# One kernel, four edits: zeros by transfer, late stores awaited elsewhere, outputs moved, two gather waits dropped

## The chip, the cores and the metric

The kernel runs on one core of a Trainium2 chip. The metric is the time on the device in microseconds; a kernel's time is the median of several runs. TensorE (PE in the rows, PEld its weight loads), VectorE (DVE), ScalarE (ACT), GpSimd (POOL) and SyncE (SP, which here only issues transfers) each work through a list of instructions of their own and wait for one another by semaphores.

## The reference

A graph convolution, a layer norm around it, and a mixture of eight experts with a shared one, all in float32, over 3125 nodes of 256 features and 50000 edges sorted by their target node. What matters here:

```
xn    = layernorm(x)
h     = xn @ W_lin1 * z                  # per node, the table that the edges read
w     = silu(edge_attr_8 @ fc_w0) @ fc_w1          # per edge
mid   = products of w, h[src] and edge_attr_4      # per edge, 8 planes of 64
y     = segment_sum(mid, dst)            # per node, 512 sums
xnew  = x + c_s * s + c_x * (y @ W_lin2 * z)
xn2   = layernorm(xnew)
out   = xnew + shared_ffn(xn2) + sum of the two best experts of 8 (xn2 @ Wr), weighted
```

## The kernel before

The nodes are padded to 25 tiles of 128 in five groups of five tiles. The edges are padded to 98 steps of 512; a step is four columns (c) of 128 edges, one edge to a partition. There are four blocks, each ended by a barrier of all engines; within a block each engine has its own list.

**Node block** (0 to some 59 us). SP loads x group by group and the tables (L222 to L270). VectorE normalises (`normalize`, L314 to L338; L333 and L335 write the normalised row), scales z (L341 to L344; ScalarE and so TensorE wait for that) and finds the span of target nodes of each step (L347 to L349), which SP stores (L247) and loads back for all partitions (L252). GpSimd fills constants and the accumulator `y_sb`, 52 blocks of 64 nodes in SBUF (L293), and later adds x to the base rows (L303). SP's order is: x, tables, weights, span store, counting in the groups of x (L249, L250: VectorE waits for that count), span load, mix weights, base stores.

**Edge block** (some 59 to 830 us). For step t, GpSimd gathers h[src] for four columns into ring buffer t mod 4 (L731); TensorE makes the hidden layer (L1061, `hidden`), the weights per edge (L1070, `radial`, into psW) and, after the products, the sums per target by matmuls with one-hot matrices (L1082, L1086, `segment`, into psY); ScalarE makes silu and the scaled one-hots (L752, L762); VectorE, in this order for step j, adds the sums of step j-2 to `y_sb` (`add_y`, L908, two halves), builds the one-hot of step j+1 (`one_hot`, L880) and forms the products of step j (`products`, L893, L895, L897). `add_y` waits for `seg_done`, which TensorE's segment of that step raises at its last matmul. Beside it, finished node tiles are mixed, normalised and stored, two tiles (p) at a time, with SP's `store_rows`, `rows_stored`, `store_cols`, `cols_stored` (L636 to L664); the last three tiles are p = LAST, after the last step (L697 to L712).

GpSimd's waits ahead of the gathers of step t (L724 to L729): the first column waits until the products of step t-4, which read that buffer, are complete; the second also until the one-hot of step t-2 is made; the third until the first two product instructions of step t-3 are done.

**Shared block** (830 to some 979 us): the shared expert and the routing. VectorE starts with four low weight parts (L1583), then `shift` (routing logits). SP loads rows and columns that the edge block stored.

**Routed block** (to the end). Some 29 tiles of 256 tokens, each of one expert. TensorE makes, slice f by slice f of the 1024 hidden units (eight), the up product of tile s (L1363) and the down product of tile s-1 (L1973). GpSimd gathers rows (L1701) and adds finished rows into the output in memory (L1782, one transfer after the other has landed). VectorE splits gelu results (L1881, L1885) and, in `output` (L1888), copies the indices (L1895), adds the bias and scales the rows; it waits for `ob_free`, which GpSimd raises as adds land. Before, `output` for the tile of two before stands behind slice 0 of a tile's VectorE work.

Times of single lines of this paragraph are in the rows further down. The functions follow.

Of the kernel before, what the change touches and what calls it, by code (L numbers as in the profile page):

```python
# [7 lines left out]
ALU = mybir.AluOpType  # L8
# [53 lines left out]
def gnn_moe_kernel(nc, x, src_t, dst_t, dst_w, sh_t, ele_t, z_t, w_sc0, w_sc1, w_l0, w_l1, fc0, fc1, w_20, w_21,  # L62
# [12 lines left out]
    with ExitStack() as whole:  # L75
# [22 lines left out]
        w_in, whi_done, wlo_done = (whole.enter_context(nc.semaphore(n)) for n in ("w_in", "whi_done", "wlo_done"))  # L98
# [44 lines left out]
def node_block(nc, v):  # L143
# [7 lines left out]
    src_sb, dst_all, w0, fc_w = v["src_sb"], v["dst_all"], v["w0"], v["fc_w"]  # L151
    assert NG % 2 == 1

    with ExitStack() as ctx:
# [56 lines left out]
        span_done = sem("span_done")  # L211
# [11 lines left out]
        def _(sp):  # L223
# [21 lines left out]

            sp.wait_ge(span_done, 1)
# [23 lines left out]
            sp.wait_ge(tab_in, 48)  # L270

        @block.gpsimd
        def _(pool):
# [19 lines left out]
            link(pool.memset(y_sb[:], 0.0))  # L293
# [202 lines left out]
def edge_block(nc, v):  # L496
# [9 lines left out]
    h_out, base_out = v["h_out"], v["base_out"]  # L506
# [13 lines left out]
    with ExitStack() as ctx:  # L520
# [87 lines left out]
        def _(sp):  # L608
# [27 lines left out]
            def store_rows(r, p):  # L636
# [5 lines left out]
                xnew, xn = place(p)  # L642
                for src, dst in ((xnew, xnew_d), (xn, xn_d)):
                    sp.dma_start(dst[0:NPAD, :].rearrange("(t p) f -> p t f", p=P)[:, at(first, n), :], src[:, 0:n, :]
                                 ).then_inc(rows_out, 16)

            def rows_stored(r, p):
                sp.wait_ge(rows_out, 32 * (r * (LAST + 1) + p + 1))
                sp.sem_inc(rows_free, 1)

            def store_cols(r, p):
# [4 lines left out]
                sp.sem_inc(u_go, 1)  # L656
                for h, part in enumerate((xhi, xlo)):
                    sp.dma_start(xT_d[h, :, :, at(first, n * P)], part[:, :, 0:n * P].bitcast(F32)).then_inc(cols_out, 16)

            def cols_stored(r, p):  # L660
                sp.wait_ge(cols_out, 32 * (r * (LAST + 1) + p + 1))
# [53 lines left out]
        def _(pool):  # L715
# [1350 lines left out]
```

## Time and profile before

| | |
|---|---|
| median of 3 runs | 1378.46 us (1373.87 to 1385.23) |
| profiled execution | 1370.54 us, span 1368.6 us, mean granted clock 0.90 |
| TensorE busy | 1162.8 us (85%) |
| VectorE busy | 769.0 us (56%) |
| ScalarE busy | 726.6 us (53%) |
| GpSimd busy | 656.8 us (48%) |
| edge gathers L731 | 392, 375.4 us busy |

Busy times count execution alone, not waits. A row of the timeline gives the start, the length, the engine, the line and the operation with output and inputs, and in brackets how long the engine sat idle before it and what released it.
### The profile page before, as it was taken

Reading aid. Unit: us, or ns where it says so; the run is one execution under the profiler, and the core shown is the slowest. Engines: PE = TensorE matmul, PEld = TensorE weight load, DVE = VectorE, ACT = ScalarE, POOL = GpSimd, SP = SyncE. Lnnn points to the kernel's source line nnn. Section 1 sums busy time; section 2 is a strip of 40 time slices with the busy share of each in tenths; the row PEclk is TensorE's granted clock in tenths of the full one; section 3 lists DMA queues with packets and bytes.
Section 4 is the critical chain, followed back from the end, with each engine's and each line's share of the span. In section 5 each row is a group of like instructions: output and inputs, shape, how many; then the busy total and the mean of one; then the engine's idle time right before and its main releaser. Section 6 shows DMA issues by size and latency. Waiting matters only on the chain. (4 is left out here: it accounts for less than half of the span.)

```text
span 1368.6 us, 31648 instructions
## 1 busy us (share of the span) xinstructions
PE 1162.8 (85%) x8904; PEld 1002.0 (73%) x8904; DVE 769.0 (56%) x1951; ACT 726.6 (53%) x2357; POOL 656.8 (48%) x695
## 2 busy tenths in 40 slices
PE   4668888798888788887898878999799999999975
PEld 3446666576666566665675667999799999999975
DVE  7734555565554545555464576645366666676643
ACT  3635766575765655665666665456244444444421
POOL 6565554555454545454544510455235555555542
PEclk9869998888898988987879897999899999999997
DMA  6552323423333333333333336233324344443222
GB/s 192 169 161 78 107 83 100 115 82 113 98 99 97 111 96 104 105 90 102 109 89 95 108 114 201 78 91 102 99 67 103 68 87 105 101 105 75 46 40 23
DMA packets 86655, 137.18 MB, mean 100 GB/s; under 512 B 14894, under 2 KB 65390, under 8 KB 86448
## 3 DMA queue, kind: packets, MB, share of 16 engines
q0 software_dynamic: 31840, 67.39, 20.5%
q1 hardware_dynamic: 50816, 65.44, 14.8%
q10 hardware_dynamic: 3920, 3.41, 0.8%
q8 instruction: 36, 0.59, 0.2%
q14 instruction: 43, 0.35, 0.1%
HBM read 99.48 MB, written 30.95 MB: 95 GB/s over the span
## 5 line engine op out<-in xcount | busy, mean ns | idle before, releaser
L731 POOL DMA_INDIRECT x_wlo<-h_tab,src_sb x392 | 375.4, 958 | 360.0 <-DVE hot L880 140.2
L762 ACT ACTIVATE hots<-hot,sh_all 128x64 f32<-128x64 f32 x1568 | 384.0, 336 | 0.4 <-issue 0.4
L1086 PE MATMUL psY<-prod,hots 128*64 128x128 f32 x2352 | 340.9, 309 | 13.0 <-issue 12.3
L1086 PEld LDWEIGHTS psY<-prod,hots 128*64 128x64 f32 x2352 | 310.5, 159 | 25.9 <-issue 25.7
L1082 PE MATMUL psY<-prod,hots 128*64 128x256 f32 x784 | 272.1, 471 | 5.4 <-issue 5.2
L908 DVE SCALAR_TENSOR_TENSOR y_sb<-psY,mask,y_sb 128x256 f32 x196 | 85.6, 477 | 253.4 <-remote 219.6
L1837 ACT ACTIVATE q_hf<-q_psA,x_b 128x256 f32<-128x256 f32 x232 | 109.9, 474 | 201.9 <-PE q_psA L1363 189.6
L1070 PE MATMUL psW<-fc_w,hid 64*128 64x256 f32 x784 | 153.9, 449 | 67.3 <-issue 50.4
L1782 POOL DMA_INDIRECT out_rows<-q_ob,q_index x58 | 118.3, 2039 | 138.0 <-issue 88.6
L752 ACT ACTIVATE hid<-psE 128x256 f32<-128x256 f32 x98 | 37.2, 380 | 276.2 <-remote 127.9
L1070 PEld LDWEIGHTS psW<-fc_w,hid 64*128 64x128 f32 x784 | 83.2, 204 | 129.0 <-issue 91.2
L1973 PE MATMUL q_psB<-x_whi,q_hhi 128*128 128x256 f32 x464 | 133.8, 288 | 9.4 <-DVE q_hlo L1885 9.3
L1363 PE MATMUL q_psA<-q_xhi,x_whi 128*128 x464 | 133.2, 287 | 7.2 <-DVE q_xlo L1875 6.9
L893 DVE TENSOR_TENSOR prod<-psW,x_wlo 128x768 f32<-128x768 f32 x98 | 93.5, 954 | 71.3 <-PE psW L1070 28.0
L1363 PE MATMUL q_psA<-q_xlo,x_whi 128*128 x464 | 131.9, 284 | 0.0
L1363 PE MATMUL q_psA<-q_xhi,x_wlo 128*128 x464 | 131.4, 283 | 0.0
L1973 PE MATMUL q_psB<-x_wlo,q_hhi 128*128 128x256 f32 x464 | 131.1, 283 | 0.0
L1973 PE MATMUL q_psB<-x_whi,q_hlo 128*128 128x256 f32 x464 | 130.6, 281 | 0.0
L1082 PEld LDWEIGHTS psY<-prod,hots 128*64 128x64 f32 x784 | 95.8, 156 | 44.7 <-issue 44.2
L1973 PEld LDWEIGHTS q_psB<-x_whi,q_hhi 128*128 128x128 f32 x464 | 88.2, 190 | 10.1 <-DVE q_hlo L1885 9.2
L1363 PEld LDWEIGHTS q_psA<-q_xhi,x_whi 128*128 128x128 f32 x464 | 88.5, 191 | 9.5 <-issue 9.4
L1885 DVE TENSOR_TENSOR q_hlo<-q_hf,q_hhi 128x256 fp32r<-128x256 f32 x232 | 93.8, 414 | 0.0
(239 smaller groups left out, 2238.3 us busy)
## 6 DMA issues: line engine op xcount, KB each, us to landing
x_raw<-in_w SPq DMA_DIRECT2D x18, 1024.0 KB
x_wlo<-h_tab,src_sb POOLq DMA_INDIRECT x392
u_y<-y_sb SPq DMA_DIRECT2D x11, 512.0 KB
x_sb<-in_x SPq DMA_DIRECT2D x5, 640.0 KB, 5.9
h_tab<-x_raw ACTq DMA_DIRECT2D x5, 640.0 KB, 3.4
base_d<-s_sb SPq DMA_DIRECT2D x5, 640.0 KB, 3.7
cols_hi<-xT_d SPq DMA_DIRECT2D x5, 640.0 KB, 4.3
cols_lo<-xT_d SPq DMA_DIRECT2D x5, 640.0 KB, 5.6
```

What stands on the lines that cost most here:

```text
L731: pool.indirect_dma_start(out=rows[t % RING][:, c, :, :].rearrange("p a u -> p (a u)"), out_offset=None, in_=h_tab, in_offset=bass.Indirec ...
L762: ins = nc.scalar.activation(hots[p][:, c, n, :], hot[p][:, c, :], ACT.Copy, scale=sh_all[:, at(j), c, n:n + 1].rearrange("p o n -> p (o n)"))
L893: nc.vector.tensor_tensor(out_p[:, :, 0:3, :], w[:, :, 2:3, :].to_broadcast([P, C, 3, MUL]), x[:, :, 1:4, :], ALU.mult)
L908: ins = nc.vector.scalar_tensor_tensor(out=acc, in0=psY[p][:, 0:FEAT], scalar=mask[:, half, at(j)], in1=acc, op0=ALU.mult, op1=ALU.add)
L1070: ins = nc.tensor.matmul(psW[:, c, :, :], hid[p][part, P * (c % 2):P * (c % 2) + P], fc_w[part, :, :], start=True, stop=True)
L1082: nc.tensor.matmul(psY[p][0:SPAN, 0:FEAT], hots[p][:, c, 0, :], prod[p][:, c, 0:4, :].rearrange("p a u -> p (a u)"), start=(c == 0), stop= ...
L1086: ins = nc.tensor.matmul(side[:, k::3 - k, :][:, 0:2, :], hots[p][:, c, k + 1, :], prod[p][:, c, 4::k + 1, :][:, 0:2, :], start=(c == 0 an ...
L1363: ins = nc.tensor.matmul(ps, w1_part(w, k, f), x(k), start=(n == 0), stop=(n == len(terms) - 1))
L1782: pool.indirect_dma_start(out=out, out_offset=bass.IndirectOffsetOnAxis(ap=index[m][:], axis=0), in_=ob[m][:], in_offset=None, compute_op= ...
L1837: nc.scalar.activation(hf[f][:], psA[f % 4][:, 0:TOK], ACT.Gelu, bias=b1_sb[:, e + 1, f:f + 1]).then_inc(gelu_done, 1)
L1885: nc.vector.tensor_tensor(hlo[:, f, :], hf[f][:], hhi[:, f, :].bitcast(F32), ALU.subtract).then_inc(hlo_done, 1)
L1973: ins = nc.tensor.matmul(psB[:, at(side), m, :].rearrange("p o f -> p (o f)"), a[:, f, P * m:P * m + P], w2_part(w, f), start=(f == 0 and ...
```

## The change

Four edits, in the four blocks.

- Node block: GpSimd zeros 18 of the 52 blocks of `y_sb`; SP copies 17 of them twice, SBUF to SBUF, 2.2 MB each, issued ahead of the span store, and waits for both at the block's end.
- Edge block: the gathers of a step's four columns wait only for the products of the step that used the buffer.
- Edge and shared block: SP no longer waits for the landing of the last rows and columns in the edge block. The shared block's SP, GpSimd, ScalarE (at their starts) and VectorE (ahead of `shift`) wait for it.
- Routed block: VectorE's `output` moves from behind slice 0 to behind slice 4 of a tile; with the last expert it stays at slice 0 for the second tile and moves from slice 1 to slice 7 for further ones. The last output has buffers of its own and does not wait for `ob_free`. GpSimd's list follows: the last gather stands behind the adds of the fourth tile from the end.

```diff
+    ZERO = (BLOCKS + 2) // 3
...
+            sp.wait_ge(pool_step, 11)
+            for i in range(2):
+                first = BLOCKS + 2 - ZERO * (i + 1)
+                sp.dma_start(y_sb[:, first:first + ZERO, :], y_sb[:, 0:ZERO, :]).then_inc(y_zero, 16)
             sp.wait_ge(span_done, 1)
             sp.dma_start(span_d, span[:]).then_inc(span_out, 16)
...
             sp.wait_ge(tab_in, 48)
+            sp.wait_ge(y_zero, 32)
...
-            link(pool.memset(y_sb[:], 0.0))
+            link(pool.memset(y_sb[:, 0:BLOCKS + 2 - 2 * ZERO, :], 0.0))
...
+                landing = end_out if isinstance(p, int) and p == LAST else rows_out
                 for src, dst in ((xnew, xnew_d), (xn, xn_d)):
...
-                                 ).then_inc(rows_out, 16)
+                                 ).then_inc(landing, 16)
...
+            sp.sem_inc(end_out, 64)
+            v["rounds"].append(R)
             with sp.Fori(0, R) as r:
                 e_load(r, 2, 0)
+                sp.wait_ge(end_out, 64 * r + 64)
+                sp.sem_inc(u_go, 1)
...
-                for p in range(ITERS - 2, LAST + 1):
-                    store_rows(r, p)
-                    rows_stored(r, p)
-                    store_cols(r, p)
-                    cols_stored(r, p)
+                store_rows(r, ITERS - 2)
+                rows_stored(r, ITERS - 2)
+                store_cols(r, ITERS - 2)
+                cols_stored(r, ITERS - 2)
+                store_rows(r, LAST)
+                sp.sem_inc(rows_free, 1)
+                store_cols(r, LAST)
+                sp.sem_inc(cols_free, 1)
...
                         if c == 0:
                             pool.wait_ge(prod_done, (r * T + max(t, RING - 1)) * 2 + 2)
-                        if c == 1 and t >= RING - 2:
-                            pool.wait_ge(hot_done, r * T + t - RING + 3)
-                        if c == 2:
-                            pool.wait_ge(prod_done, (r * T + t) * 2 + 3)
                         pool.sem_inc(gather_turn, 1)
...
+            sp.wait_ge(v["end_out"], v["rounds"][0] * 64 + 64)
+            sp.sem_inc(v["end_stored"], 1)
...
+            pool.wait_ge(v["end_stored"], 1)
...
             act.sem_inc(gelu_done, 4)
+            act.wait_ge(v["end_stored"], 1)
...
             for n in range(4):
                 low_weights(n)
+            dve.wait_ge(v["end_stored"], 1)
             shift()
...
-            with pool.Fori(1, all_but_three) as d:
+            with pool.Fori(1, all_but_four) as d:
...
+            for d in range(4):
+                landed(all_but_four + (d - 1), 1)
+                add(all_but_four + d, 0, d == 3)
+                landed(all_but_four + d, 0)
+                add(all_but_four + d, 1, d == 3)
+                if d == 0:
+                    rows_of(within(all_but_four + 4, TILES + 1))
...
-                dve.wait_ge(ob_free, s * SUB + SUB)
+                if not last:
+                    dve.wait_ge(ob_free, s * SUB + SUB)
...
-                    if f == 0 and done is not None:
+                    if f == turn and done is not None:
                         output(*done)
-                    if f == 1 and early is not None:
-                        output(*early)
                     if f == FC - 1 and late is not None:
                         output(*late)
...
+                     None if last else split_w1, late=(within(first + 2), e) if last else None,
+                     turn=0 if last else 4)
                 dve.sem_inc(begun, 1)
                 further(dve, n, first, lambda s, e=e, last=last:
-                        tile(s, e, None if last else (s, e), early=(within(s + 1, TILES), e) if last else None))
-            output(first + n + 1, EXPERTS - 1)
+                        tile(s, e, None if last else (s, e), late=(within(s + 1, TILES), e) if last else None))
+            output(first + n + 1, EXPERTS - 1, True)
```

## Rows read from the trace of the kernel before

**Rows 1.** Table of stretches: busy us (instructions) per engine, granted clock, DMA share, GB/s.
```profile
9.00:22.00 13.00, 3.31 (x10) 2.37 (x11) 12.24 (x21) 0.77 (x2) 6.93 (x1) 1.00 0.94 305
400.00:500.00 100.00, 83.58 (x646) 64.29 (x647) 54.11 (x110) 62.83 (x242) 48.28 (x50) 0.85 0.32 95
980.00:1369.00 389.00, 351.91 (x2904) 348.39 (x2902) 226.95 (x724) 156.95 (x318) 186.03 (x174) 0.96 0.37 79
```

**Rows 2.** Line L908 by itself: duration, first and last start, what ended idle time before it.
```profile
L908 DVE SCALAR_TENSOR_TENSOR y_sb<-psY,mask,y_sb x196: 468/475/485, 93.2 to 807.5; 128x256 f32 x196
...
  remote: 219.6, 38
```

**Rows 3.** Timeline from 119 to 136: VectorE, GpSimd, TensorE; start, length, [idle before <- releaser].
```profile
120.50 0.87 DVE L908 SCALAR_TENSOR_TENSOR y_sb<-psY,mask,y_sb 128x256 f32 x2 [6.37 <-remote]
121.29 0.41 DVE L880 TENSOR_TENSOR hot<-iota_row,key 128x256 f32<-128x256 f32 x1
...
123.09 0.95 DVE L897 TENSOR_TENSOR prod<-psW,x_wlo 128x768 f32<-128x768 f32 x1
...
134.10 0.88 DVE L908 SCALAR_TENSOR_TENSOR y_sb<-psY,mask,y_sb 128x256 f32 x2 [6.41 <-remote]
...
122.51 0.95 POOL L731 DMA_INDIRECT x_wlo<-h_tab,src_sb  x1 [3.61 <-DVE hot L880]
...
131.53 0.95 POOL L731 DMA_INDIRECT x_wlo<-h_tab,src_sb  x1 [0.30 <-issue]
...
128.73 0.93 PE L1086 MATMUL psY<-prod,hots 128*64 128x128 f32 x7
```

**Rows 4.** The same timeline from 400 to 416: VectorE, GpSimd, TensorE.
```profile
404.04 0.95 DVE L897 TENSOR_TENSOR prod<-psW,x_wlo 128x768 f32<-128x768 f32 x1
...
415.26 0.88 DVE L908 SCALAR_TENSOR_TENSOR y_sb<-psY,mask,y_sb 128x256 f32 x2 [6.62 <-remote]
...
412.48 0.95 POOL L731 DMA_INDIRECT x_wlo<-h_tab,src_sb  x1 [0.30 <-issue]
...
408.01 0.93 PE L1086 MATMUL psY<-prod,hots 128*64 128x128 f32 x7
```

**Rows 5.** Line L731, the edge gathers, by itself: who waited for it (us, times).
```profile
  DVE prod L893: 7.6, 2
```

**Rows 6.** Timeline of the first 25 us: GpSimd, VectorE, SP, ScalarE.
```profile
4.74 11.19 POOL L293 MEMSET y_sb<- 128x13312 f32 x1
...
9.07 6.91 DVE L333 TENSOR_SCALAR xn<-x_sb,mv,rstd 128x64 f32<-128x64 f32 x1
...
20.70 1.73 DVE L319 BATCH_NORM_STATS2 stats<-x_sb 128x6 f32 x5 [0.69 <-SPq L250]
...
16.12 0.63 SPq L243 DMA_DIRECT2D w<-in_fc  x2
...
24.39 0.30 ACT L402 ACTIVATE root<-mv,eps 128x5 f32<-128x5 f32 x1
```

**Rows 7.** Timeline from 815 to 833: VectorE and SP at the end of the edge block.
```profile
823.61 0.96 DVE L978 TENSOR_TENSOR u_xlo<-u_xT,u_xhi 128x768 fp32r<-128x768 f32 x1 [5.34 <-ACT u_xhi L800]
830.13 2.50 DVE L1583 TENSOR_TENSOR x_wlo<-x_raw,x_whi 128x512 fp32r<-128x512 f32 x4 [5.56 <-PEq L520]
...
826.04 0.61 SPq L658 DMA_DIRECT2D xT_d<-u_xlo  x1
```

**Rows 8.** SP's waits from 810 to 835: us in total, times, longest.
```profile
SPq L662 <- DMA xT_d<-u_xlo: 4.4, 2, 2.5
```

**Rows 9.** Groups by line from 940 to 1369: busy us, mean ns, idle before by releaser.
```profile
L1895 DVE COPY q_index<-x_meta_all 128x1 int32 x58 | 8.6, 148 | 108.9 <-issue 70.7 <-POOLq L1789 38.1
```

**Rows 10.** Timeline of GpSimd at the end: the last adds into the output.
```profile
1351.53 1.55 POOL L1782 DMA_INDIRECT out_rows<-q_ob,q_index  x1 [4.43 <-issue]
1357.62 1.55 POOL L1782 DMA_INDIRECT out_rows<-q_ob,q_index  x1 [4.55 <-DVE q_ob L1900]
1362.26 1.55 POOL L1782 DMA_INDIRECT out_rows<-q_ob,q_index  x1 [3.09 <-DMA out_rows<-q_ob,q_index]
```

More of the change, by code:

```diff
@@ L96, in gnn_moe_kernel @@
         cols_lo = keep("cols_lo", [P, KC, SH], F32R)
-        w_in, whi_done, wlo_done = (whole.enter_context(nc.semaphore(n)) for n in ("w_in", "whi_done", "wlo_done"))
+        w_in, whi_done, wlo_done, end_out, end_stored = (whole.enter_context(nc.semaphore(n)) for n in (
+            "w_in", "whi_done", "wlo_done", "end_out", "end_stored"))
+        rounds = []
         with ExitStack() as graph:
@@ L210, in node_block @@
         pool_step, dve_step = sem("pool_step"), sem("dve_step")
-        span_done = sem("span_done")
+        span_done, y_zero = sem("span_done"), sem("y_zero")
         passed = sem("passed")
@@ L656, in store_cols @@
                 sp.sem_inc(u_go, 1)
+                landing = end_out if isinstance(p, int) and p == LAST else cols_out
                 for h, part in enumerate((xhi, xlo)):
-                    sp.dma_start(xT_d[h, :, :, at(first, n * P)], part[:, :, 0:n * P].bitcast(F32)).then_inc(cols_out, 16)
+                    sp.dma_start(xT_d[h, :, :, at(first, n * P)], part[:, :, 0:n * P].bitcast(F32)).then_inc(landing, 16)
             def cols_stored(r, p):
-                sp.wait_ge(cols_out, 32 * (r * (LAST + 1) + p + 1))
+                sp.wait_ge(cols_out, 32 * (r * LAST + p + 1))
                 sp.sem_inc(cols_free, 1)
@@ L1729, in routed_block @@
         ob = [sb(f"q_ob{m}", [P, FEAT]) for m in range(SUB)]
+        end_index = [sb(f"q_end_index{m}", [P, 1], I32) for m in range(SUB)]
+        end_ob = [sb(f"q_end_ob{m}", [P, FEAT]) for m in range(SUB)]
+        end_biased = sb("q_end_biased", [P, SUB, FEAT])
         psA = [pb(f"q_psA{i}") for i in range(4)]
@@ L1776, in _, with add @@
             pool.sem_inc(ob_free, 3 * SUB)
-            def add(d, m):
+            def add(d, m, last=False):
                 pool.wait_ge(ob_done, d * SUB + m + 1 + 2 * SUB)
@@ L1782, in add @@
                 pool.indirect_dma_start(
-                    out=out, out_offset=bass.IndirectOffsetOnAxis(ap=index[m][:], axis=0),
-                    in_=ob[m][:], in_offset=None, compute_op=ALU.add).then_inc(added, 16)
+                    out=out, out_offset=bass.IndirectOffsetOnAxis(ap=(end_index if last else index)[m][:], axis=0),
+                    in_=(end_ob if last else ob)[m][:], in_offset=None, compute_op=ALU.add).then_inc(added, 16)
             def landed(d, m):
@@ L1886, in low, with output @@
                                         ).then_inc(hlo_done, 1)
-            def output(s, e):
+            def output(s, e, last=False):
                 side = dve.snap(s % 2)
+                rows_out = end_biased if last else biased
                 done = within(s - 2)
-                dve.wait_ge(ob_free, s * SUB + SUB)
+                if not last:
+                    dve.wait_ge(ob_free, s * SUB + SUB)
                 dve.wait_ge(down_done, s + 1)
                 for m in range(SUB):
-                    nc.vector.tensor_copy(index[m][:], meta_all[:, at(done), m, 0:1].rearrange("p o c -> p (o c)"))
-                    nc.vector.tensor_tensor(biased[:, m, :], psB[:, at(side), m, :].rearrange("p o f -> p (o f)"),
+                    nc.vector.tensor_copy((end_index if last else index)[m][:], meta_all[:, at(done), m, 0:1].rearrange("p o c -> p (o c)"))
+                    nc.vector.tensor_tensor(rows_out[:, m, :], psB[:, at(side), m, :].rearrange("p o f -> p (o f)"),
                                             b2_sb[:, e + 1, :], ALU.add).then_inc(biased_done, 1)
@@ L1899, in output, with tile @@
                     dve.wait_ge(biased_done, s * SUB + m + 1)
-                    nc.vector.tensor_scalar(ob[m][:], biased[:, m, :],
+                    nc.vector.tensor_scalar((end_ob if last else ob)[m][:], rows_out[:, m, :],
                                             meta_all[:, at(done), m, 1:2].rearrange("p o c -> p (o c)").bitcast(F32),
                                             None, ALU.mult).then_inc(ob_done, 1)
-            def tile(s, e, done=None, after=None, early=None, late=None):
+            def tile(s, e, done=None, after=None, late=None, turn=4):
                 high(s, 0)
```

20 lines of the change are left out of this document (7 added, 13 removed).

## The prediction, made before the changed kernel was seen

> **What bounds the kernel now.** I read the table of stretches first. In the edge stage, of which one stretch of 100 us stands for seven alike, TensorE is busy 84 of 100 us, VectorE 54 and GpSimd 48, at a granted clock of 0.85 on average (2.4 GHz in some 70% of it, 1.2 in the rest); in the routed stage TensorE is busy 352 of 389 us [rows 1]. So the routed stage has at most 37 us to give, and the edge stage holds engines that take turns at waiting. Its steps end in the adds of the edge sums, L908, two for each of 98 steps, from 93.2 to 807.5: 7.3 us a step. VectorE sat idle 219.6 us in 38 places ahead of them, 5.8 us each, until something that the profile calls remote [rows 2].
>
> The timeline of such a place shows what that is [rows 3]. The add of a step starts at 120.50, the products of that turn end at 124.04 (123.09 + 0.95), and the segment matmuls that use them end at 129.66 (128.73 + 0.93). The add that needs these starts at 134.10, 4.4 us late. What runs in between is a burst of eight gathers on GpSimd, the first at 122.51, the last from 131.53 to 132.48; 1.6 us behind it the update arrives. A second, later place is alike [rows 4]: segment done at 408.94, gathers until 413.43, add at 415.26, 1.8 us behind. I read this as: while gathers follow each other without a gap, TensorE's signals come late or not at all until the burst and its transfers are over. It is a reading of the times; the profile names no cause. By it the end of the burst, not TensorE's work, decides when two steps are over; the first place spends 13.6 us on them (120.50 to 134.10).
>
> **The change, part by part.** The sum is made against the profiled execution: 1370.5 us, span 1368.6. It lies 7.9 us under the median of the runs (1378.5), so 7.9 is added at the end.
>
> **Edge gathers.** Two waits per step go. Before, the second gather of a step waits for a one-hot (L880), the third for the first products of the step after the one whose rows it overwrites; afterwards all four go as soon as the products of four steps before are complete. The 392 gathers stay, and GpSimd needs 1.26 us for each in a run (0.95 and a gap of 0.30). What is late next is the start of a burst. Before, it opens 2.0 us after the add (122.51 against 120.50), right behind the one-hot. Afterwards the three gathers that waited there have gone in the burst before; the next are released only by the whole products, at 124.04, and GpSimd starts 0.8 us behind what releases it (121.29 + 0.41, then 122.51): at 124.85. The eight then stand without a gap, 8 x 1.26 - 0.30 = 9.8 us, to 134.6; with 1.6 us more the update comes at 136.2 instead of 134.0: **+2.1 us for two steps.** In the second place the products end at 404.99, the burst runs from 405.8 to 415.6, the add starts at 417.4 instead of 415.26: +2.1 again. For 38 places that is +80; the first burst of the stage, which no products hold back, grows by three gathers, +3.8. The upper end of this mechanism is +84.
> What takes from it: the segment matmuls end 4.8 us after the burst's new start in the first place, in the second only 3.1 (408.94 against 405.8). Where a signal that early still gets through, the cycle takes three steps: 4.4 us from add to burst, 12 x 1.26 - 0.30, and 1.8 us, 21.0 us or 7.0 a step, against 7.3 now: nothing lost. I take 30 of the 38 places as still held, nearer to the first row, since the update of the second was held before as well: **+63**. Below, the bound is the gain from rows that land earlier, at most the 7.6 us that VectorE waited for gathered rows [rows 5], unless cycles grow to four steps (a rival).
>
> A rule of the Trainium skill speaks against this reading. "SBUF — State Buffer", section Who interferes with whom, says that DMA never contends with a compute engine, and that the port pair which GpSimd shares is shared with VectorE alone. By that rule TensorE's results would not be held up by gathers; the rows show results that come only with the burst's end. What the rule would make of the time is the first rival.
>
> **Zeros of the edge sums.** The memset of y_sb takes 11.19 us, 4.74 to 15.93, for 52 blocks; 18 of them take 3.87, to 8.6. VectorE's first normalisation, L333 at 9.07, takes 6.91 us and ends with the memset, so group 0's rows come some 6.4 us earlier [rows 6]; that is the upper bound. Group 1 gives less. Its statistics start at 20.70, in SP's order behind the span store, and SP issues until 16.75 (16.12 + 0.63) and now has two more transfers. At 0.3 to 0.6 us each (that row: two in 0.63) the statistics start about 18.6; with their 1.73 us and 0.6 for mean and hand-over (an estimate) the root can go at 21.0. It stood at 24.39 behind group 0's evictions, which move up by 6.4. **-3.4**; bounds -6.4 and +2. The two transfers move 4.5 MB behind the tables; at the 305 GB/s of the stretch of such loads [rows 1] they take 15 us. The span store and its table wait behind them; what covers it is that the table is read only when VectorE makes the keys at the block's end, and that the base stores behind it in SP's order wait for GpSimd's sums anyway.
>
> **Last columns.** SP issues the last columns without the wait for the last rows, and leaves the block without a wait for either. The low columns are done at 824.57 (823.61 + 0.96); the second store is issued at 826.04 to 826.65, and its landing waited for 2.5 us, to 829.15 [rows 7, 8]. From there to VectorE's first instruction of the shared stage, at 830.13, it is 1.0 us. Afterwards both stores (1.3 us) start at 824.7, and the stage at 827.0: **-3.1**; bounds 0 and -4. Behind the new wait, on VectorE, stands the routing shift, after four low weights of 2.50 us in all; the columns land at about 826.0 + 2.5 = 828.5, and VectorE comes there at 829.5. If that cover is gone, the landing's lateness counts, 1 us or so.
>
> **Routed outputs.** The output of a tile moves four of eight slices later in VectorE's order. VectorE sat idle 108.9 us ahead of the 58 index copies that open 29 outputs, 3.8 a tile [rows 9], waiting for buffers that the adds into the output free, one add behind the other. Much of that wait passes meanwhile; but TensorE, which fills this stage, idles 37 us in all. Adds start 2 to 4 us later relative to TensorE, and at the end they are the chain: their starts are 6.1 us apart where VectorE's output lies between (1351.53, 1357.62) and 4.6 where it doesn't (1357.62, 1362.26) [rows 10]. The last output no longer waits for buffers, so one such step loses 1.5 us. The last gather moves behind an add; GpSimd runs it while that add lands. **0**; bounds -8 and +5.
>
> Sum: 1370.5 + 63 - 3.4 - 3.1 + 0 = 1427; with 7.9, **1435 us**.
>
> **Rivals.**
> First: the bursts hold nothing up, and the late updates have a cause that stays (where the skill's rule leads). For it: the profile writes remote and names no gather. Against: the 1.6 and 1.8 us in both places. Then the gathers' new order costs nothing and up to 7.6 us come back: 1378.5 - 6.5 = 1372, down to 1364; **1370**.
> Second, on the other side: the later burst leaves TensorE alone for 4.4 us instead of 2.0 after an add, signals pass, and cycles run over four steps: 4.4 + 16 x 1.26 - 0.30 + 1.8 = 26.1 us, 6.5 a step against 7.3, over 98 steps -75; **1297** if all do, 1335 if half do. It decides once most updates pass at 3 to 5 us into a burst. Against it: the two updates above were held.
> Third: the bursts break into fours, and a third of the places still pay: 1372 + 25 = **1397**.
> Fourth: the zero transfers hold the span table past its use, and the first part is +2 instead of -3.4; it moves any of these by 5.
>
> **How the numbers follow.** The forecast (1415 to 1460 on its own) has 0.50, the third rival 0.12, the first 0.21, the second 0.13, what lies between 0.04. A measurement of this kernel can tell about 1% from no change, 14 us: 1365 to 1392. Slower by over 1%: the forecast and most of the third, 0.61; within 1%: most of the first and parts of the others, 0.19; faster: the second and the first's low end, 0.20. The range takes in the first's middle, and +84 with the loss bounds of the rest: 1362 to 1462.
>
> **What would show it.** Right: the gathers of a cycle stand eight in a row, the first 4.4 us after an add; L908 waits some 38 times for 7 us and more, to the end of a burst; the adds take 55 to 85 us more from first to last; L333's first row takes a fraction of 6.91 us; the shared stage follows the low columns within 2.5 us. Wrong: adds that start in the middle of a burst, or as many steps in less time.

## The result, and the profile after

The changed kernel is slower: 1428.5 us (median of 10 runs, 1419.7 to 1440.0) against 1384.0 of the kernel before in as many runs (1373.9 to 1392.5); ratio 1.034, 95% interval 1.030 to 1.038. Ratios, here and below, compare only executions in the faster of the two states in which a kernel's executions fall, so they can differ by some tenths of a per cent from the quotient of the medians (here 1.032). The forecast was 1435 in a range of 1362 to 1462. The profiled executions, at span 1417.0 against 1368.6, differ by 48.4 us, and the traces put that in these stretches:

| stretch | before | after | difference |
|---|---|---|---|
| start to the first edge gather | 63.3 | 65.7 | +2.4 |
| first gather to first add (L908, now L921) | 29.9 | 34.1 | +4.2 |
| first add to last add | 714.3 | 758.4 | +44.1 |
| last add to VectorE's first instruction of the shared stage | 22.6 | 19.4 | -3.2 |
| from there to TensorE's first transpose of the routed stage | 149.5 | 149.6 | +0.1 |
| from there to the end | 388.9 | 389.8 | +0.9 |

TensorE's granted clock over the edge stage is 0.85 before and 0.86 after, so the loss there is not one of the clock.

Line L921 of the changed kernel by itself (duration, first and last start, what ended the idle time before it), where [rows 2] show L908: 41 places now wait for remote, 6.6 us each instead of 5.8.

```profile
L921 DVE SCALAR_TENSOR_TENSOR y_sb<-psY,mask,y_sb x196: 471/476/486, 99.8 to 858.2; 128x256 f32 x196
...
  remote: 271.1, 41
```

A place as forecast, in the timeline of VectorE, GpSimd and TensorE (start, length, engine, line), where [rows 4] show one of before. The release comes at 431.79, the products are complete at 436.40 and 440.18 (only the second is shown), the burst opens at 437.21, 0.8 us behind the first of them, eight gathers run to 446.98. The segment matmuls have been done since 442.03 (440.83 + 1.20), and the add comes at 448.89, 1.9 us behind the burst: two steps in 17.1 us. The working of the forecast gave 17.0 for such a place.

```profile
431.79 0.87 DVE L921 SCALAR_TENSOR_TENSOR y_sb<-psY,mask,y_sb 128x256 f32 x2 [5.43 <-remote]
...
439.23 0.95 DVE L910 TENSOR_TENSOR prod<-psW,x_wlo 128x768 f32<-128x768 f32 x1
448.89 0.87 DVE L921 SCALAR_TENSOR_TENSOR y_sb<-psY,mask,y_sb 128x256 f32 x2 [8.72 <-remote]
...
437.21 0.95 POOL L744 DMA_INDIRECT x_wlo<-h_tab,src_sb  x1 [5.31 <-DVE prod L910]
...
446.02 0.96 POOL L744 DMA_INDIRECT x_wlo<-h_tab,src_sb  x1 [0.30 <-issue]
...
440.83 1.20 PE L1099 MATMUL psY<-prod,hots 128*64 128x128 f32 x7
```

A place of another kind, 290 us earlier. The segment ends at 155.50, 6.0 us into a burst of eight (149.54 to 159.49), and the add starts at 156.82, in the middle of it: the signal got through, 1.3 us late. Two steps take 15.0 us there (from the add at 148.66 to the one at 163.63, not shown), where [rows 3] had 13.6.

```profile
156.82 0.88 DVE L921 SCALAR_TENSOR_TENSOR y_sb<-psY,mask,y_sb 128x256 f32 x2 [3.48 <-PE psY L1099]
...
149.54 1.14 POOL L744 DMA_INDIRECT x_wlo<-h_tab,src_sb  x1 [4.81 <-DVE prod L910]
...
158.54 0.95 POOL L744 DMA_INDIRECT x_wlo<-h_tab,src_sb  x1 [0.30 <-issue]
...
154.49 1.01 PE L1099 MATMUL psY<-prod,hots 128*64 128x128 f32 x7
```

The traces show two more things about these places. They record when each semaphore was raised. Of TensorE's updates in the edge stage that can be matched with the instruction that raised them, 94 of 276 came over 1 us behind its end in the kernel before, and 124 of 287 in the changed one; of VectorE's (411 and 436) and ScalarE's (166 and 156) not one did. So, as far as they can be matched, it is TensorE's signals alone that come late, and they are late for ScalarE too, which waits for remote ahead of silu (first row below, of the changed kernel's groups by line: busy us, mean ns, idle before by releaser). And TensorE itself stands still there, ahead of matmuls that wait for nothing that the profile shows (`issue`, second row for one of its lines): 102.7 us in all its lines in the edge stage before, 114.2 after, 0 in those runs below in which no signal is held. The profile models the ends of matmuls; that the results were ready is read from the matmuls that TensorE started behind them.

```profile
L765 ACT ACTIVATE hid<-psE 128x256 f32<-128x256 f32 x98 | 37.1, 379 | 321.7 <-remote 255.4
L1099 PE MATMUL psY<-prod,hots 128*64 128x128 f32 x2352 | 354.0, 306 | 58.9 <-issue 57.1
```

The node block, where [rows 6] show before, in the timeline of GpSimd, VectorE and ScalarE. The memset takes 3.94 us, the normalisation of group 0 is no longer held (0.31 us for 6.91), the root of group 1 goes at 21.64 instead of 24.39. But ScalarE waits 4.05 us, until 37.39, for the first store of h_tab, which was issued at 25.26 (not shown). Behind that stands the root of group 3, and VectorE waits 4.64 us for it.

```profile
4.76 3.94 POOL L301 MEMSET y_sb<- 128x4608 f32 x1
...
10.05 0.31 DVE L341 TENSOR_SCALAR xn<-x_sb,mv,rstd 128x64 f32<-128x64 f32 x1
...
39.45 0.19 DVE L335 RECIPROCAL rstd<-root 128x5 f32<-128x5 f32 x1 [4.64 <-ACT root L410]
...
21.64 0.30 ACT L410 ACTIVATE root<-mv,eps 128x5 f32<-128x5 f32 x1 [2.25 <-DVE mv L332]
...
37.39 0.47 ACT L427 ACTIVATE x_raw<-node_psH,zi 128x256 f32<-128x256 f32 x1 [4.05 <-DMA h_tab<-x_raw]
```

What the store landed behind is in the table of stretches (columns as in [rows 1]): from 20 to 32 the DMA engines are full, at 427 GB/s, with the zeros.

```profile
20.00:32.00 12.00, 9.28 (x45) 7.09 (x46) 10.55 (x40) 9.01 (x26) 6.99 (x15) 1.00 1.04 427
```

SP's waits in that block show that the span store, too, landed behind them (us, times, longest). That wait cost nothing visible: SP waits another 13.4 us for GpSimd's sums behind it, and VectorE waits nowhere for the span.

```profile
SPq L259 <- DMA span_d<-span: 17.5, 1, 17.5
SPq L274 <- POOL s_sb L311: 13.4, 3, 6.7
```

The end of the edge block, for [rows 7], in the timeline of VectorE and SP. The low columns are done at 875.26, the second store goes at 875.95, and the shared stage starts at 877.56, 2.3 us behind the low columns instead of 5.6.

```profile
874.30 0.96 DVE L991 TENSOR_TENSOR u_xlo<-u_xT,u_xhi 128x768 fp32r<-128x768 f32 x1 [5.34 <-ACT u_xhi L813]
877.56 2.50 DVE L1600 TENSOR_TENSOR x_wlo<-x_raw,x_whi 128x512 fp32r<-128x512 f32 x4 [2.30 <-PEq L528]
...
875.95 0.61 SPq L668 DMA_DIRECT2D xT_d<-u_xlo  x1
```

SP's waits there, for [rows 8]: the landing is now awaited in the shared block.

```profile
SPq L1458 <- DMA xT_d<-u_xlo: 1.5, 1, 1.5
```

The routed stage, for [rows 9]: the groups of the index copies (busy us, mean ns, idle before by releaser). VectorE's wait ahead of the copies falls from 108.9 to 18 us.

```profile
L1920 DVE COPY q_index<-x_meta_all 128x1 int32 x56 | 8.0, 144 | 15.0 <-issue 9.4 <-POOLq L1810 5.5
...
L1920 DVE COPY q_end_index<-x_meta_all 128x1 int32 x2 | 0.3, 150 | 3.0 <-PE q_psB L1997 3.0
```

GpSimd's last adds in the timeline, for [rows 10]: the last output's first add follows the one before it after 4.7 us. But the last of them starts 13.2 us behind TensorE's last matmul (1397.64), where it was 10.5 before (1351.75; neither matmul is shown). TensorE's part of the stage is 1.6 us shorter, and the stage is 0.9 us longer in all.

```profile
1395.30 1.55 POOL L1803 DMA_INDIRECT out_rows<-q_ob,q_index  x1 [5.44 <-DVE q_ob L1925]
1401.35 1.55 POOL L1803 DMA_INDIRECT out_rows<-q_ob,q_index  x1 [4.50 <-issue]
1406.08 1.55 POOL L1803 DMA_INDIRECT out_rows<-q_end_ob,q_end_index  x1 [3.19 <-DMA out_rows<-q_ob,q_index]
1410.87 1.55 POOL L1803 DMA_INDIRECT out_rows<-q_end_ob,q_end_index  x1 [3.24 <-DMA out_rows<-q_end_ob,q_end_index]
```

### The profile page after: what moved, and what is told of

Its sections match the earlier page's. It is cut to its first block and busy times, and to the rows that moved or that the text cites. A ratio compares the mean times of both kernels' runs of the same rounds, so it can differ in the third digit from the quotient of the medians.

```text
span 1417.0 us, 31556 instructions
## 1 busy us (share of the span) xinstructions
PE 1178.0 (83%) x8904; PEld 999.9 (71%) x8904; DVE 769.8 (54%) x1951; ACT 725.9 (51%) x2357; POOL 636.1 (45%) x695
## 3 DMA queue, kind: packets, MB, share of 16 engines
q1 hardware_dynamic: 51104, 69.90, 14.8%
## 5 line engine op out<-in xcount | busy, mean ns | idle before, releaser
L744 POOL DMA_INDIRECT x_wlo<-h_tab,src_sb x392 | 380.4, 970 | 399.2 <-DVE prod L910 285.6
L1099 PE MATMUL psY<-prod,hots 128*64 128x128 f32 x2352 | 354.0, 306 | 58.9 <-issue 57.1
L1099 PEld LDWEIGHTS psY<-prod,hots 128*64 128x64 f32 x2352 | 304.3, 156 | 92.3 <-issue 91.7
L921 DVE SCALAR_TENSOR_TENSOR y_sb<-psY,mask,y_sb 128x256 f32 x196 | 85.5, 477 | 290.5 <-remote 271.1
L1083 PE MATMUL psW<-fc_w,hid 64*128 64x256 f32 x784 | 142.2, 466 | 59.4 <-DVE prod L910 39.8
L1803 POOL DMA_INDIRECT out_rows<-q_ob,q_index x56 | 91.3, 1630 | 155.6 <-issue 90.7
L1095 PEld LDWEIGHTS psY<-prod,hots 128*64 128x64 f32 x784 | 95.9, 154 | 70.5 <-issue 70.0
L906 DVE TENSOR_TENSOR prod<-psW,x_wlo 128x768 f32<-128x768 f32 x98 | 93.6, 955 | 85.7 <-remote 46.0
L1904 DVE CAST q_hhi<-q_hf 128x256 fp32r<-128x256 f32 x232 | 70.3, 304 | 118.3 <-ACT q_hf L1860 114.9
L910 DVE TENSOR_TENSOR prod<-psW,x_wlo 128x768 f32<-128x768 f32 x98 | 92.8, 947 | 0.0
```

What stands on the lines that cost most here:

```text
L744: pool.indirect_dma_start(out=rows[t % RING][:, c, :, :].rearrange("p a u -> p (a u)"), out_offset=None, in_=h_tab, in_offset=bass.Indirec ...
L906: nc.vector.tensor_tensor(out_p[:, :, 0:3, :], w[:, :, 2:3, :].to_broadcast([P, C, 3, MUL]), x[:, :, 1:4, :], ALU.mult)
L910: nc.vector.tensor_tensor(out_p[:, :, 5:8, :], w[:, :, 3:4, :].to_broadcast([P, C, 3, MUL]), x[:, :, 1:4, :], ALU.mult).then_inc(prod_done, 1)
L1083: ins = nc.tensor.matmul(psW[:, c, :, :], hid[p][part, P * (c % 2):P * (c % 2) + P], fc_w[part, :, :], start=True, stop=True)
L1095: nc.tensor.matmul(psY[p][0:SPAN, 0:FEAT], hots[p][:, c, 0, :], prod[p][:, c, 0:4, :].rearrange("p a u -> p (a u)"), start=(c == 0), stop= ...
L1099: ins = nc.tensor.matmul(side[:, k::3 - k, :][:, 0:2, :], hots[p][:, c, k + 1, :], prod[p][:, c, 4::k + 1, :][:, 0:2, :], start=(c == 0 an ...
```

## The experiments

The rows under each show the add of the edge sums by itself (first and last start, places that waited for remote) unless the text says otherwise.

### The gather waits alone

```diff
 # the kernel before
-                        if c == 1 and t >= RING - 2:
-                            pool.wait_ge(hot_done, r * T + t - RING + 3)
-                        if c == 2:
-                            pool.wait_ge(prod_done, (r * T + t) * 2 + 3)
```

> The kernel before with only the two waits of the edge gathers taken out; everything else as before. Theory (bursts hold TensorE's signals): the gathers stand in runs of four and eight, the adds L908 take 758 us from first to last instead of 714, the first add comes some 4 us later after the first gather (24 gathers in the first burst instead of 21), the whole kernel is 45 to 50 us longer: ratio 1.033 to 1.037. Rival (the other three edits make most of the loss, the gathers little): ratio under 1.01, adds within 714 to 725 us.

1435.1 us against 1383.3, ratio 1.033 (1.024 to 1.042), as expected. The adds take 774.5 us, 16 more than the 758 expected; the first comes 34.2 us after the first gather (63.7).

```profile
L904 DVE SCALAR_TENSOR_TENSOR y_sb<-psY,mask,y_sb x196: 472/475/485, 97.9 to 872.4; 128x256 f32 x196
...
  remote: 296.2, 41
```

The loss is this edit's. The rival, that the other three make it, falls.

### The other three edits

```diff
 # the changed kernel
                             pool.wait_ge(prod_done, (r * T + max(t, RING - 1)) * 2 + 2)
+                        if c == 1 and t >= RING - 2:
+                            pool.wait_ge(hot_done, r * T + t - RING + 3)
+                        if c == 2:
+                            pool.wait_ge(prod_done, (r * T + t) * 2 + 3)
```

> The changed kernel with the two waits of the edge gathers put back; zeros by transfer, late stores and routed outputs as in the change. Theory: the three edits are worth +2.4 (first gather at 65.7 instead of 63.3), -3.2 (last add to first instruction of the shared stage 19.4 instead of 22.6) and +0.9 (routed stage), which is 0 in sum: ratio 0.995 to 1.005, adds 714 us from first to last. Rival (the edits act on each other, and zeros that come late or a later stage take part in the loss): ratio over 1.015.

1381.0 us against 1383.3, ratio 0.998 (0.995 to 1.001): nothing that can be told from no change, as expected. The adds take 722.6 us here and 714.3 in the profile of before, with the same waits: in two further runs with these waits they take 726.4 and 727.3. So single executions differ by up to 13 us in this stage, the profile of before is the shortest of the four, and 44 and 60 are well outside that.

### The zeros alone

```diff
 # the kernel before, with
+    ZERO = (BLOCKS + 2) // 3
+            sp.wait_ge(pool_step, 11)
+            for i in range(2):
+                ... two transfers of 17 blocks, ahead of the span store
-            link(pool.memset(y_sb[:], 0.0))
+            link(pool.memset(y_sb[:, 0:BLOCKS + 2 - 2 * ZERO, :], 0.0))
```

> The kernel before with only the zeros changed (18 blocks by GpSimd, 34 by two transfers). Theory (the two transfers fill the DMA engines from 20 to 32, and the first store of h_tab lands behind them, which ScalarE's third group waits for): the first gather at 65 to 66 instead of 63.3, one wait of ScalarE for the store of h_tab of about 4 us. Rival (SP's wait for the span store does it): ScalarE waits for no store, and the node block ends late only because the span table does.

One execution, 1394.7 us. The first gather starts at 65.2 instead of 63.3. Of ScalarE's waits in the node block (us, times, longest) the one for the store of h_tab is there, but with 1.7 us, not 4; SP's wait for the span store is 16.9 us. From 20 to 32 the engines moved 426 GB/s.

```profile
ACT x_raw L425 <- DMA h_tab<-x_raw: 1.7, 1, 1.7
```

SP's waits in the same stretch:

```profile
SPq L257 <- DMA span_d<-span: 16.9, 1, 16.9
```

So the transfers cost this block some 2 us where they were to give 3.4. The wait for the store is half of what was expected, but its length is not its cost: it ends at 37.06 here and at 37.39 in the changed kernel, and is shorter because ScalarE comes to it later (TensorE's granted clock from 20 to 32 is 0.72 here, 1.00 there). What follows is paced by its end in both. The next run goes round both waits.

### Two memsets in place of the transfers

```diff
 # the run with the other three edits, without the two transfers
             link(pool.memset(y_sb[:, 0:BLOCKS + 2 - 2 * ZERO, :], 0.0))
+            pool.wait_ge(span_done, 1)
+            link(pool.memset(y_sb[:, BLOCKS + 2 - 2 * ZERO:BLOCKS + 2, :], 0.0))
```

> As the run before (gather waits as in the kernel before), but the zeros are written by GpSimd alone, in two memsets: 18 blocks at first, the other 34 once VectorE has found the span (7.3 us, in GpSimd's idle time before the base sums), no transfers. Theory (the zero transfers cost by holding up ScalarE's stores of the table, and the memset costs only where VectorE's normalisation stands beside it): group 0 is normalised by 11, group 1 from 22, the first gather at 59 to 60 instead of 63.3; with -3.2 and +0.9 the kernel is 5 to 6 us shorter: ratio 0.994 to 0.998. Rival (the second memset holds VectorE's work on group 1 as the first held group 0's): first gather at 63 or later, ratio 0.998 to 1.001.

1370.6 us against 1383.3, ratio 0.991 (0.989 to 0.994): 12.7 us less, where 5 to 6 were expected. The stretches of the node block give what was worked out; where the rest comes from isn't traced. In GpSimd's timeline the second memset fills time in which the engine had nothing to do, and the first edge gather starts 4.3 us earlier than before, 7.1 us earlier than with the transfers (66.1).

```profile
13.43 7.35 POOL L298 MEMSET y_sb<- 128x8704 f32 x1 [4.74 <-DVE span L354]
...
59.03 1.16 POOL L745 DMA_INDIRECT x_wlo<-h_tab,src_sb  x1 [7.04 <-issue]
```

### A quarter of the bytes

```diff
 # the gather waits alone, and
                         pool.indirect_dma_start(
-                            out=rows[t % RING][:, c, :, :].rearrange("p a u -> p (a u)"), out_offset=None, in_=h_tab,
+                            out=rows[t % RING][:, c, 0, :], out_offset=None, in_=h_tab.rearrange("n (a u) -> (n a) u", u=MUL),
```

Four plain transfers that fill the ring ahead of the first step are not shown.

> The two waits taken out, and each gather brings only the first quarter of a row (64 of 256 numbers; the other planes of the ring keep what a plain transfer put there before the first step, so the sums are of other data). The same instructions and the same number of rows, a quarter of the bytes. Theory C (GpSimd's own work of writing the lists of a gather holds the signals): bursts of eight as before, the next add 1.0 to 1.9 us behind the last gather, adds 740 to 770 us from first to last. Theory D (the transfers' bytes hold them): adds start inside bursts, adds below 700 us.

One execution, 1440.5 us. The adds take 771.8 us (774.5 with whole rows), and 39 places wait as long as with whole rows (7.4 us each for 7.2). The transfers' bytes are not what holds the signals.

```profile
L908 DVE SCALAR_TENSOR_TENSOR y_sb<-psY,mask,y_sb x196: 470/475/486, 104.9 to 876.7; 128x256 f32 x196
...
  remote: 288.6, 39
```

### Plain transfers in place of gathers

```diff
 # the gather waits alone, and
-                        pool.indirect_dma_start(
-                            out=..., out_offset=None, in_=h_tab,
-                            in_offset=bass.IndirectOffsetOnAxis(ap=src_sb[:, t, c:c + 1], axis=0),
-                        ).then_inc(row_in[t % ITER], 16)
+                        pool.dma_start(
+                            rows[t % RING][:, c, :, :].rearrange("p a u -> p (a u)"),
+                            h_tab[(t * C + c) % NT * P:(t * C + c) % NT * P + P, :],
+                        ).then_inc(row_in[t % ITER], 16)
```

> The two waits taken out, and in place of each gather GpSimd issues a plain transfer of 128 rows that lie one behind the other (other rows than the edges name, so the sums are of other data): the same bytes into the same buffers with the same semaphores, no list of indices. A plain issue of this engine took 0.58 us in the routed stage. Theory C (the writing of a list by GpSimd holds the signals, be it for a plain transfer or not): bursts shorter, in proportion to the time of an issue, and adds still behind their ends. Theory D (bytes): adds held until the transfers of a burst have landed, as with the gathers. Rival (only indirect transfers hold): adds start while issues still run, the adds take 500 to 600 us from first to last.

One execution, 1120.3 us. The adds take 486.2 us, a little under the rival of the expectation (500 to 600), and none waits for remote. The adds' line and what it waits for:

```profile
L904 DVE SCALAR_TENSOR_TENSOR y_sb<-psY,mask,y_sb x196: 472/476/486, 76.5 to 562.7; 128x256 f32 x196
...
  PE psY L1082: 30.4, 58
```

Issues in GpSimd's timeline, and one of VectorE's products:

```profile
63.11 10.88 POOL L727 DMA_DIRECT2D x_wlo<-h_tab  x20 [6.45 <-issue]
...
304.03 2.14 POOL L727 DMA_DIRECT2D x_wlo<-h_tab  x4 [2.35 <-DVE prod L893]
...
72.41 0.96 DVE L889 TENSOR_TENSOR prod<-psW,x_wlo 128x768 f32<-128x768 f32 x1 [1.85 <-PE psW L1066]
```

This shows what the edge stage costs without the hold, 5.0 us a step (TensorE is busy 491 of 500 us, at a granted clock of 0.99), and, with the quarter rows, that GpSimd's work on a gather and not its data makes it. Most runs of issues are short, four in 2.1 us. But the first is 20 long and takes 10.9 us without a gap, longer than a burst of eight gathers (9.8 us), and in it the products start at 72.41, 50 ns behind the matmuls that they wait for (done at 72.36). In the kernel before, the first run of 21 gathers held a segment that was done at 78.83 until the add at 93.16. So a run of plain issues as long as the gathers' held nothing, in the one place where there is one.

### Gaps between gathers

```diff
 # the gather waits alone; first run
+                        if c > 0:
+                            link(pool.memset(blank[:], 0.0))
 # second run
+                        if c == 0:
+                            pool.sem_inc(gather_turn, 1)
+                            for _ in range(5):
+                                link(pool.memset(blank[:], 0.0))
```

> The two waits taken out as in the run with that edit alone, and between the four gathers of a step a small memset on GpSimd (256 elements a partition, about 0.3 us, awaited before the next gather), so that a gather starts every 1.7 us or so instead of every 1.26. Theory A (any gap between gathers lets TensorE's signals through): adds start while gathers still run, a step costs GpSimd's 6.8 us, the adds take 680 to 720 us from first to last. Theory B (a signal waits until the gathers with their transfers are drained, 1.6 us behind the last, and a gap of half a us doesn't do that): eight gathers take 13 us, two steps 20, the adds take 950 us or more.

> The two waits taken out, and ahead of the four gathers of each step five such memsets in a chain, a pause of about 2 us. Theory B (signals come when a burst is drained, 1.6 to 1.9 us behind the last gather): no run of eight is left, the adds fall in the pauses or right behind them, and a step costs 5.0 + 2 to 2.5 us: 690 to 740 us from first to last, against 758 without the pause. Rival (held for a count of gathers or until GpSimd has nothing at all to do): runs of two steps with the pause inside, 758 + 49 x 2 = 850 us or more.

First run (one execution, 1392.4 us against 1383.1 before): 743.9 us from first to last add, and no place that waits for remote; theory B, that a signal waits for the drained transfers, falls, since a gap of 1.1 us is shorter than the 1.6 to 1.9 us at which most held signals of the kernel before come. Theory A is right in that, but its 680 to 720 us were too few: the stage is now GpSimd's, a step is 7.5 us of gathers and memsets and not 6.8, and VectorE waits 316.7 us for rows. Second run (one execution, 1373.1 us): 727.9 us, one such place left, a GpSimd step of 7.5 us too; the pause is 2.6 us, not 2. Both are shorter than the run without gaps (774.5) although GpSimd has more to do. GpSimd's timeline of the first run:

```profile
402.37 0.33 POOL L727 MEMSET blank<- 128x256 f32 x1
403.51 0.96 POOL L729 DMA_INDIRECT x_wlo<-h_tab,src_sb  x1 [0.81 <-POOL blank L727]
```

Who waited for its gathers (us, times):

```profile
  DVE prod L891: 316.7, 85
```

The adds of the second run:

```profile
L908 DVE SCALAR_TENSOR_TENSOR y_sb<-psY,mask,y_sb x196: 472/474/485, 80.1 to 808.0; 128x256 f32 x196
...
  remote: 3.1, 1
```

### How much of a gap

Four runs on the kernel with two memsets, its gather waits taken out as in the change, and a gap ahead of the first gather of each step (the third run: of the first and the third).

```diff
+                        if c == 0:                # third run: c % 2 == 0
+                            pool.sem_inc(gather_turn, 1)
+                            link(pool.memset(blank[:], 0.0))      # fourth run: three of them
 # second run: awaited a step later
+                            pool.wait_ge(pool_step, t)
+                            pool.memset(blank[:], 0.0).then_inc(pool_step, 1)
```

> The kernel with two memsets, its two gather waits taken out as in the change, and one small memset of GpSimd, awaited, ahead of the four gathers of each step: a gap of 1.1 us (0.33 and 0.81, as between the gathers with a gap each) in place of 0.30. Theory E (a gap of about 1.1 us lets TensorE's signals through, drained or not, and runs of four are too short to hold them): no wait for remote ahead of the adds, GpSimd is the bound with 4 x 0.95 + 3 x 0.30 + 1.14 = 5.9 us a step, the adds take 570 to 590 us, the kernel 1220 to 1235 us, ratio 0.885 to 0.895. Theory B' (the longer pause of 2.6 us was what it took after runs of four; 1.1 us serves only after runs of two): holds come back, adds over 680 us.

> As the run with an awaited memset, but the memset is awaited only before the next one, a step later: a gap of 0.6 us ahead of each four gathers. Theory E' (any instruction of another kind between gathers is enough): 4 x 0.95 + 3 x 0.30 + 0.65 = 5.35 us a step, adds 520 to 535 us, kernel 1170 to 1185 us. Theory E (it takes a gap of some length, or GpSimd's sequencer waiting): the burst goes on over the memset, runs of eight hold the signals as in the change, adds over 740 us.

> As the run with one awaited memset a step, with a second one ahead of the third gather: gaps of 1.1 us behind every two gathers. Theory F (a signal is held only once the gathers have run some 3 us and more since the last gap; 2.2 us of gathers between gaps is short enough, 4.7 was not): no wait for remote ahead of the adds, GpSimd is the bound with 4 x 0.95 + 2 x 0.30 + 2 x 1.14 = 6.7 us a step, adds 655 to 670 us, kernel 1300 to 1315 us, ratio 0.94 to 0.95. Theory G (what counts is the share of time that GpSimd's gathers take, not how they are cut): holds stay as with one gap, adds 700 us or more.

> As the run with one awaited memset a step, with three in a chain: one gap of about 1.9 us behind every four gathers, a GpSimd step as long as with two gaps of 1.1 (4 x 0.95 + 3 x 0.30 + 1.9 = 6.6 us). Theory B (held signals come 1.6 to 1.9 us behind the last gather, so a gap of 1.9 lets them out each time): adds 650 to 675 us, ratio 0.94 to 0.95. Theory F (the gathers of a run, not the gap, decide: 4.7 us of them are too long): some signals held through the run and let out in the gap, adds 680 to 720 us, ratio 0.96 to 0.98.

| gap | adds, first to last | places held, us | time | ratio to before |
|---|---|---|---|---|
| 0.5 us every four (second run) | 772.5 | 41, 295.5 | 1430.1 | 1.033 (1.027 to 1.039) |
| 1.1 us every four (first) | 738.3 | 39, 164.0 | 1370.9 | 0.989 (0.984 to 0.994) |
| 1.1 us every two (third) | 663.0 | 0 | 1299.0 | 0.933 (0.930 to 0.935) |
| 1.9 us every four (fourth) | 650.5 | 60, 135.7 | 1284.6 | 0.923 (0.921 to 0.925) |

The first row refutes theory E', that any instruction between gathers is enough. The second refutes E: 1.1 us that frees everything behind one or two gathers leaves 39 places held behind four, with some half of the wait. In the third F holds, with a GpSimd step of 6.7 us and nothing held. In the fourth B's number for the adds came true and F's did not: signals are still held through a run of four, and the gap lets them out each time, 2.3 us a place. The ratios of the last two are better than the 0.94 to 0.95 expected. The third run's adds, and TensorE's line of the segment, which is now never idle without a wait:

```profile
L921 DVE SCALAR_TENSOR_TENSOR y_sb<-psY,mask,y_sb x196: 474/475/484, 75.7 to 738.7; 128x256 f32 x196
...
L1099 PE MATMUL psY<-prod,hots 128*64 128x128 f32 x2352 | 330.9, 306 | 0.0
```

GpSimd's timeline of the fourth run:

```profile
403.69 0.96 POOL L745 DMA_INDIRECT x_wlo<-h_tab,src_sb  x1 [0.30 <-issue]
404.64 1.07 POOL L743 MEMSET blank<- 128x256 f32 x3
406.51 0.96 POOL L745 DMA_INDIRECT x_wlo<-h_tab,src_sb  x1 [0.81 <-POOL blank L743]
```

Its adds:

```profile
L922 DVE SCALAR_TENSOR_TENSOR y_sb<-psY,mask,y_sb x196: 474/476/486, 75.0 to 725.5; 128x256 f32 x196
...
  remote: 135.7, 60
```

This last kernel, which leaves nothing out, is the best of the study: 7.7% faster than the kernel before, of which the other edits with the two memsets make some 0.9%.

## Why the prediction was right

**What bounds the kernel**: right. The reading that a run of gathers holds TensorE's signals stood on two places of one trace. The runs bear it out from three sides: the edit to the gathers' waits alone gives the whole loss, a quarter of the bytes changes nothing, and gaps in the runs give back more than the change lost. "Until the burst and its transfers are over" was too narrow: the add starts 1.5 to 2.0 us behind the last gather of a run in 31 of the 38 places before, but after in only 17 of 41; in 8 it comes 0.2 to 0.4 us behind it and in 10 inside a run. And the prediction did not see that TensorE itself stands still there.

**Edge gathers**: right in place, and the size was too high. The sum has +63, the measured difference is 48.3: +44.1 from first to last add, and +4.2 for the first burst, for which the prediction worked out +3.8 and then left it out of its sum. The number of bursts of eight came out as taken, 31 for 30, with 22 of four beside them. The mis-sized term is the +2.1 us for each. A place that is held to the end of its burst costs what was worked out (17.1 us for 17.0). But from one add that VectorE waited over 2 us for to the next, two steps on, it took 14.8 us in the mean before (25 of these cycles; the 13.6 of [rows 3] is among the shortest) and 15.9 after (34): +1.1. In seven of the 26 cycles after that hold one burst of eight, the add starts inside the burst, as at 156.82; these take 14.0 us in the mean, the other 19 take 16.8. The prediction had taken that place's kind as surely held, and the kind with an earlier segment as in doubt; it was rather the other way round: of nine bursts whose segment was done 3.1 to 3.5 us in, eight held it, of the 22 with 4.0 us and more, 15. The sign that was named for wrong, adds in the middle of a burst, occurs in 10 of the 41 places, and of the signs named for right the 55 to 85 us more for the adds was missed.

**Where the rule of the Trainium skill leads** ("SBUF — State Buffer", Who interferes with whom): the first rival, with a time of 1370, falls. As far as the rule speaks of a transfer's data, the quarter rows agree with it: the bytes hold nothing up. The measurement differs in what it leaves out, TensorE's signals in a run of gathers: 271.1 us of VectorE's waits in the changed kernel, 0 with a gap of 1.1 us behind every two gathers.

**Zeros**: wrong in sign, by 5.8 us: -3.4 forecast, +2.4 measured, which is the fourth rival. The steps of the working came true up to group 1 (the root at 21.64 for 21.0). What failed is the cover of the transfers: the prediction looked at SP's own list, where the cover held (the base stores wait for GpSimd's sums anyway), and the transfers also stand ahead of ScalarE's stores of h_tab, on a list of its own but on the same DMA engines. With the zeros written by GpSimd in its idle time the block is 4.3 us shorter than before.

**Last columns**: right, -3.2 for -3.1, the cover too: the landing is awaited 1.5 us by SP, and VectorE goes on with the routing shift at 879.98 with no idle time ahead of it (not shown).

**Routed outputs**: right, +0.9 for 0. VectorE's 108.9 us of waits were worth nothing while TensorE and the chain of adds were not waiting for VectorE; the end falls 2.7 us later behind TensorE, within the 2 to 4 forecast.

**The sum**: 1435 forecast, 1428.5 measured. That it is so near is in part luck: two errors of opposite sign stand in it (15 us too much for the gathers, 6 too little for the zeros), and the kernel before came out at 1384.0 in ten runs, 5.6 us above the three that the sum was put on; from there it would have given 1441. The range, 1362 to 1462, took in the first rival's time as well, so that the time lies in it says little; the stretches and the runs do.

## What to carry to other kernels

When an engine's update comes at the end of another engine's burst time after time, though no list of waits joins the two, take the burst for a resource and count how long its runs get before a wait that cuts them is taken out. The two waits removed here looked like lost lead for the gathers; they were what cut the runs, and cutting them in their place on purpose, with 1.9 us in which GpSimd does next to nothing, gave 7.7% together with the other edits, against 0.9% with the two waits. And a transfer put where its own list has room still has to be set against what other lists send through the same engines then.

## What the runs showed of the hardware

- A gather of 128 rows takes GpSimd 0.95 us and a gap of 0.30, with rows of 1024 bytes and of 256 alike; a plain transfer of 128 KB took 0.54.
- While gathers follow each other without a gap, results of TensorE that are ready become known late, and TensorE idles without a wait that the profile shows (114.2 us after, 0 with a gap behind every two gathers). Places in which the add was held: 38 before, 41 after. Cut by 1.1 us every two gathers: none. By 0.5 every four: 41 again. By 1.9 every four: 60, at 2.3 us each. What in the chip does this stays open: the runs exclude the bytes, and one run of 20 plain issues in 10.9 us, in which nothing was held, speaks against the mere length of GpSimd's work. Gaps between 1.1 and 1.9 us behind four gathers, and more than that one long run of plain transfers, were not tried.
- The two copies within SBUF ran at 427 GB/s together with what else moved, and a store of another list, issued 7 us behind the issue of the second, was awaited until 37.4, 12 us after its own issue (a store of h_tab took 3.4 in the median before).
